# Mixing two attention distributions on TensorE instead of POOL

**Profile.** How to read it: one execution, slowest core, us unless ns; L and a number is a source line. 1 busy time by engine, 2 the same in 40 slices (tenths; PEclk the granted TensorE clock), 3 DMA queues, 4 the chain that set the end, 5 groups by cost and what they waited for, 6 DMA issues and landing times.

```text
span 200.8 us, 3474 instructions
## 1 busy us (share of the span) xinstructions
PE 160.3 (80%) x920; PEld 114.6 (57%) x923; DVE 170.9 (85%) x521; ACT 143.1 (71%) x294; POOL 135.0 (67%) x221
## 2 busy tenths in 40 slices
PE   6499997967853969794799893698859849978895
PEld 6345444523422537762647691694545749977794
DVE  3475899975999999999969999999999999998601
ACT  2163399696998588997569959768669778656840
POOL 2866588889766989893982927595563977636640
PEclk9999999999999999999669999799999997999999
DMA  4620000000000000000000000000000000000100
GB/s 131 190 71 2 3 2 0 0 2 2 0 0 2 3 2 0 5 15 0 13 2 2 16 0 13 0 5 2 28 13 0 2 0 16 15 0 18 41 16 26
DMA packets 6537, 3.29 MB, mean 16 GB/s; under 512 B 880, under 2 KB 6512, under 8 KB 6512
## 3 DMA queue, kind: packets, MB, share of 16 engines
q1 hardware_dynamic: 6512, 3.02, 5.3%
HBM read 1.97 MB, written 1.05 MB: 15 GB/s over the span
## 4 chain that ended last, share of the span: by engine, by line
DVE 46%; PE 20%; issue 15%; POOL 11%; ACT 4%; DMA 1%; DVEq 1%; ACTq 0%; POOLq 0%
DVE sg L937 5%; PE work L543 5%; DVE scores L899 5%; PE work L704 5%; DVE p_sparse L997 4%; DVE near L946 4%; DVE m L959 3%; DVE m L961 3%; PE work L565 3%; PE score L613 3%; DVE tanh_g L914 2%; PE work L664 2%; DVE tied L970 2%; DVE scores L1024 2%; ACT sg_skip L763 2%
## 5 line engine op out<-in xcount | busy, mean ns | idle before, releaser
L763 ACT ACTIVATE sg_skip<-scores,nthr 128x1024 bf16<-128x1024 f32 x32 | 36.6, 1146 | 8.5 <-POOL nthr_off L463 5.8
L613 PE MATMUL score<-kT,qT 128*128 128x512 f32 x64 | 32.0, 625 | 0.5 <-DVE scores L899 0.5
L704 PE MATMUL work<-vo,pT 128*128 128x128 f32 x256 | 32.2, 281 | 0.0
L793 ACT ACTIVATE pT<-work 128x512 f32<-128x512 f32 (+1 forms) x48 | 23.5, 524 | 10.7 <-PE work L543 7.4
L704 PEld LDWEIGHTS work<-vo,pT 128*128 128x128 f32 x256 | 31.0, 198 | 0.0
L493 POOL TENSOR_TENSOR p_sparse<-p_sparse,p_causal 128x128 f32<-128x128 f32 (+7 forms) x16 | 26.2, 1638 | 1.3
L997 DVE SCALAR_TENSOR_TENSOR p_sparse<-scores,tau 128x1024 f32<-128x1024 f32 x16 | 23.1, 1482 | 2.4 <-issue 1.7
L543 PE MATMUL work<-ident,p_sparse 128*128 128x128 f32 x128 | 19.4, 290 | 5.0 <-DVE mu_var L884 1.5
L899 DVE TENSOR_SCALAR_CACHE_REDUCE scores<-score 128x512 f32<-128x512 f32 (+3 forms) x44 | 21.9, 537 | 1.5 <-PE score L613 1.3
L946 DVE SCALAR_TENSOR_TENSOR near<-scores,nside,sg 128x1024 f32<-128x1024 f32 x16 | 22.5, 1440 | 0.0
L481 POOL TENSOR_SCALAR ratio<-zinv,zsum 128x2 f32<-128x2 f32 x16 | 4.2, 262 | 25.2 <-DVE zinv L1034 25.0
(11 more groups left out here) (140 smaller groups left out, 371.8 us busy)
## 6 DMA issues: line engine op xcount, KB each, us to landing
x_in<-L_attn_x_dram SPq DMA_DIRECT2D x4, 256.0 KB, 3.8
out_dram<-x_in SPq DMA_DIRECT2D x16, 64.0 KB, 1.5
wi_gate<-L_ffn_w_gate_dram SPq DMA_DIRECT2D x1, 192.0 KB, 2.6
wi_up<-L_ffn_w_up_dram SPq DMA_DIRECT2D x1, 192.0 KB, 2.7
wi_down<-L_ffn_w_down_dram SPq DMA_DIRECT2D x1, 192.0 KB, 3.6
w_in<-L_attn_Wk_dram SPq DMA_DIRECT2D x1, 64.0 KB, 2.7
w_in<-L_attn_Wq_dram SPq DMA_DIRECT2D x1, 64.0 KB, 2.4
w_in<-L_attn_Wv_dram SPq DMA_DIRECT2D x1, 64.0 KB, 2.1
```

The lines of the kernel that those rows point to most:

```text
L613: mm(score_bank[h][:, :], q, kT[:, b * S + h * HALF:b * S + (h + 1) * HALF], start=True, stop=True).then_inc(half_filled[h], 1)
L704: last = mm(bank("attend", t)[:, 0:D], pT[:, t % 2, k * P:(k + 1) * P], v, start=(k == TB), stop=(k == TB - 1))
L763: a_(dst, scores[:, t % XR, :], ACT.Sign, bias=nthr[:, r, row_tile(t):row_tile(t) + 1], scale=1.0, accum_out=signs[:, r, row_tile(t):row_t ...
L793: a_(pT[:, t % 2, n * CT * P:n * CT * P + w], bank("turn", t, n)[:, 0:w], ACT.Copy).then_inc(drain_sem("turn", t, n), 1)
```

**Timings so far.**

- median of 3 runs: 203.15 us (202.84 to 204.6)
- span of the profiled execution: 200.8 us
- PE busy: 160.3 us (80%)
- PEld busy: 114.6 us (57%)
- DVE busy: 170.9 us (85%)
- ACT busy: 143.1 us (71%)
- POOL busy: 135.0 us (67%)
- POOL, causal part times ratio (L492), 16 instructions: 14.8 us
- POOL, sum into the sparse part (L493), 16 instructions: 26.2 us
- PE, turning the sparse part (L543), 128 matmuls: 19.4 us
- the chain that ended last, by engine: DVE 46%, PE 20%, issue 15%, POOL 11%, ACT 4%

**Computes.**

```python
w_attn = softmax(where(causal, -inf, raw)) @ V
c_attn = softmax(Q @ Kc.T * scale) @ Vc            # Kc, Vc: means of 4 rows
top_vals, top_idx = top_k(raw, 64)
sparse = zeros_like(raw).at[bi, si, top_idx].set(top_vals)
s_attn = softmax(sparse) @ V
out = (w_attn + c_attn + s_attn) / 3.0
x = x + out @ Wo + bo + ffn(xn)
```

**Modification.**

`mix` is gone from POOL. POOL now makes, per tile, a diagonal matrix of the row ratios. In `turn`, each transpose of a sparse block that has a causal part stays open in PSUM, and a float matmul of the causal block with that diagonal is accumulated onto it. The buffer of two diagonals makes POOL's `ratios(t)` wait until both halves of tile t-2 are turned. The causal exponential of tile t now waits for the turning of tile t-3, no longer for its mixing. The order of the other stages is as it was.

```diff
@@ GPSIMD_ORDER: every mix,t is left out, nothing else is moved
+        ratio_diag = sb("ratio_diag", [P, 2, P])
...
-        mixed = sem("mixed")
+        diag_ready = sem("diag_ready")
...
                 chain(g.tensor_scalar(ratio[:, r, :], zinv[:, r, 0:2], zsum[:, r, 2:3], 1.0, ALU.mult, ALU.mult))
 
+                if t >= 2:
+                    await_fill(pool, "turn", t - 2, 0)
+                    await_fill(pool, "turn", t - 2, 1)
+                g.tensor_scalar(ratio_diag[:, t % 2, :], ident[:, :], ratio[:, r, 0:1], 1.0, ALU.mult,
+                                ALU.mult).then_inc(diag_ready, 1)
                 pc = p_comp[:, t % 3, :]
                 g.tensor_scalar(pc, pc, ratio[:, r, 1:2], 1.0, ALU.mult, ALU.mult).then_inc(comp_scaled, 1)
-
-            def mix(t):
-                r = row_tile(t)
-
-                w = causal_width(t)
-                pw, ps = p_causal[:, t % 3, 0:w], p_sparse[:, t % 4, 0:w]
-                pool.wait_ge(comp_scaled, t + 1)
-                chain(g.tensor_scalar(pw, pw, ratio[:, r, 0:1], 1.0, ALU.mult, ALU.mult))
-                g.tensor_tensor(ps, ps, pw, ALU.add).then_inc(mixed, 1)
...
                 if n == 2:
                     pe.wait_ge(comp_scaled, t + 1)
-                elif n * HALF < causal_width(t):
-                    pe.wait_ge(mixed, t + 1)
                 else:
                     pe.wait_ge(exp_sparse, t + 1)
+                    if n * HALF < causal_width(t):
+                        pe.wait_ge(exp_causal, t + 1)
+                        pe.wait_ge(diag_ready, t + 1)
                 acquire(pe, "turn", t, n)
                 for j in range(CC if n == 2 else CT):
-                    src = p_comp[:, t % 3, j * P:(j + 1) * P] if n == 2 else \
-                        p_sparse[:, t % 4, (n * CT + j) * P:(n * CT + j + 1) * P]
-                    last = turned(bank("turn", t, n)[:, j * P:(j + 1) * P], src)
+                    dst = bank("turn", t, n)[:, j * P:(j + 1) * P]
+                    if n == 2:
+                        last = turned(dst, p_comp[:, t % 3, j * P:(j + 1) * P])
+                        continue
+                    keys = slice((n * CT + j) * P, (n * CT + j + 1) * P)
+                    shared = keys.start < causal_width(t)
+                    last = mm(dst, p_sparse[:, t % 4, keys], ident[:], start=True, stop=not shared, is_transpose=True)
+                    if shared:
+                        last = mm(dst, p_causal[:, t % 3, keys], ratio_diag[:, t % 2, :], start=False, stop=True)
                 last.then_inc(fill_sem("turn", t, n), 1)
...
                 if which == 0:
                     if t >= 3:
-                        act.wait_ge(mixed, t - 2)
+                        await_fill(act, "turn", t - 3, 0)
+                        await_fill(act, "turn", t - 3, 1)
```

More of the change, by code:

```diff
@@ L94 @@
 xn16,3 comp_v,2 comp_v,3 q16,3 ratios,0 hidden,0,0 count,1,5 xb,0 xb,1 hidden,0,1 count,0,7 ratios,1
[L95 to L100, removed]
+hidden,0,2 count,1,6 muvar,3 q16,2 count,1,7 ratios,2 ratios,3 count,0,8 count,0,9 hidden,1,0
+count,0,10 xb,2 ratios,4 hidden,1,1 count,0,11 hidden,1,2 count,1,8 count,1,9 muvar,2
+ratios,5 count,0,12 count,1,10 count,1,11 xb,3 ratios,6 count,0,13 hidden,3,0 hidden,3,1
+count,1,12 count,1,13 count,0,14 ratios,7 ratios,8 hidden,3,2 hidden,2,0 count,0,15 ratios,9
+count,1,14 count,1,15 hidden,2,1 hidden,2,2 ratios,10 ratios,11 ratios,12
+ratios,13 ratios,14 ratios,15
 """
@@ L533, in _ @@
                    "comp_v": comp_v, "dequant": dequant, "hidden": hidden, "ln_stats": ln, "muvar": guess,
-                   "count": count, "ratios": ratios, "mix": mix, "xb": xb}
+                   "count": count, "ratios": ratios, "xb": xb}
             for stage, *a in parse(GPSIMD_ORDER)[0]:
```

**Outcome.** Faster: a run takes 3.0% less time than it did.

The changed kernel takes 197.56 us (median of 4 runs, 195.76 to 198.51) where the kernel before takes 203.24 us beside it: the ratio is 0.9703, with a 95% interval of 0.9638 to 0.9768. It is faster by 3.0%, or 5.7 us. The profiled executions have spans of 196.5 us and 200.8 us.

What follows compares the result with a forecast made beforehand. The prediction took VectorE, partly held by POOL's mixing, to set the pace where the change acts. It summed 203.15 - 8 (VectorE relief) + 5 (products) + 0.2 (end) to about 200.4 us and predicted 200.5 us, range 194 to 208.

Steps and rivals of the forecast that it cites:

- VectorE sets the pace and is held while POOL runs: From 130 to 183 us the chain of waits is nearly all VectorE, whose busy time is partly lost beside POOL's mixing.
- The two overlaps: Two VectorE operations beside POOL mixing sums, a two-element one and a 128x128 mask, said to cost 1.9 and 2.1 us.
- The size of that relief: Mixing leaving POOL takes an estimated 0.6 us each off VectorE over 14 tiles ahead of the tail, so 8 us.
- mixing's latency lies mostly off the path: POOL's latency between the reciprocal and the turning, about 3 us a tile, goes, but mostly off the path.
- The diagonals: On POOL, the change adds a diagonal, estimated at 0.4 us a tile, while removing mixing's 41.0 us over 16 tiles.
- The cost of the products: On TensorE, 72 more float products at 0.244 us make 17.6 us; 5 us come through as VectorE waiting.
- The last stretch: In the last 15 us, the last three tiles' 7 blocks add 1.7 us against 1.5 us of TensorE idle gaps closed.
- The way to a slower kernel: TensorE bounds the middle, half of 17.6 us comes through, VectorE's relief becomes waiting: about 208 us; slower by over 1%, 0.30.

**Why the prediction was right in direction and too small.**

The main cause of the 5.7 us is that POOL's mixing no longer holds up VectorE. The same two operations, put back on POOL with a result that nothing reads, took the kernel from 197.56 back to 204.9 us and VectorE's busy time from 150.9 to 162.1 us. With POOL filled up to its old busy time (134.1 us, before 135.0) by operations of two elements, the kernel took 197.49 us and VectorE was busy for 151.9 us.

The forecast was 200.5 us, 2.7 us below before, the sum of 8 us of relief for VectorE, 5 us of cost on TensorE and 0.2 us at the end; the time came out 197.56 us, inside the stated range but with twice the gain. Point by point:

- **That VectorE sets the pace and is held while POOL runs: right in the main.** The two overlaps it rested on are two elements in 2.00 us and a mask in 2.37 us. With the two POOL operations put back, the two elements took 2.06 us again and the mask up to 1.24 us; with the products left out as well, the mask took up to 2.46 us. That the chain from 130 to 183 us is nearly all VectorE was read too strongly: of its 53 us VectorE has 33.9, TensorE 10.5 and ScalarE 2.7. The Trainium skill, page "SBUF — State Buffer", section "Who interferes with whom", says that VectorE and GpSimd share one pair of SBUF ports as an exclusive lock, for VectorE operations with two SBUF inputs or in a two-port mode, and that the second to issue blocks until the first has finished. The trace agrees: the operations held longest have two inputs in SBUF or are `tensor_scalar` ones, and the short ones end within 0.15 us of POOL's, while taking 128x512 scores out of PSUM took 0.68 us at the mean both before and after.
- **The size of that relief, 0.6 us a tile and 8 us in all: the step that failed.** The hold by the two mixing operations adds up to 19.7 us in the trace before, 1.2 us a tile, and VectorE's busy time fell by 20.0 us. In time, the two operations put back cost 13.7 us in a kernel without the products and 7.3 us in one with them, though they then held VectorE for only 12.9 and 11.1 us. The estimate was drawn from two instances and a guess at how often they occur. The grouped rows of before had the answer: the mask's mean was 514 ns where its median was 280 ns, and the sign flips' mean was 812 ns where their least was 473 ns.
- **That mixing's latency lies mostly off the path, so that the sum had nothing for it: open.** With the wait for mixing gone, the two operations still on POOL and no products, the kernel took 200.8 us against 203.54 us. That these 2.7 us are latency is not shown, since VectorE was also busy for 4.8 us less. The diagonals, estimated at 0.4 us a tile, took 0.5 us of POOL's time.
- **The cost of the products, 17.6 us of work of which 5 come through: the work nearly right, the share too small.** The work was 15.8 us, at 0.22 us a block in place of 0.244. Of this 10.4 us came through, where VectorE was free. With VectorE still held only 4.0 us did, close to the 5 forecast. That a freed VectorE leaves TensorE less idle time to hide the work in fits this and is argued; VectorE was also held for less when the products came. The two terms were sized as if each were alone.
- **The last stretch, 1.7 us more against 1.5 us of gaps closed: half wrong.** From the start of the last tile's mask to the end took 12.9 us before (187.9 to 200.8) and 14.1 us after (182.4 to 196.5): 1.2 us more in place of 0.2. The 14 instructions of the 7 blocks came, about 1.5 us at 0.22 us a block. The gaps were not there to close: in the last 15 us before, TensorE was idle for only 0.7 us until its last product.
- **The way to a slower kernel, with TensorE as the bound of the middle: its mechanism happened.** TensorE was busy over 9.8 of every 10 us from 115 us until the last tiles. It limited the gain and did not undo it, since VectorE's relief was larger than what TensorE took back. The 208 us given for it do not follow from its parts: half of 17.6 us on 203.15 us with no relief left is 212 us.

The outcome can be split into three steps. Taking away the wait for mixing, with two long operations kept on POOL and no products, gave -2.7 us. Taking the long operations off POOL gave -13.7 us, and adding the products +10.4 us. These are steps between the same two ends, so that they add up to -6.0 us is no test of the shares; the changed kernel's own comparison gave -5.7. The forecast had 0, -8 and +5.2. Its two main terms were both too small, and in this order their errors nearly cancel (-3.3 against -2.8): that the time lay inside the range is in part luck. With the last two steps in the other order they are +4.0 for the products and -7.3 for the relief, near the forecast ones, and the 2.7 us that the sum had at nothing are again what is missing. What is shown in either order is the size of VectorE's hold, 19.7 us in place of 8. How much of the 2.7 us belongs to it stays open.

**What to carry to other kernels.**

Where one engine paces a stretch, compare the mean of each of its operations with the median or the least of the same shape before counting what it would gain. A mean far above them can be time lost to a neighbour, and here it was: it came back when the long operations were taken off POOL. Operations of two elements in their place did not hold VectorE; mixing itself, cut into short pieces, was not run. When a change moves work onto another engine and also frees the pacing one, size the two together, since the same products cost 4.0 us while VectorE was held and 10.4 us once it was free.

**What the runs showed of the hardware beyond that.**

The hold works both ways. With the two mixing operations put back on POOL, a POOL operation on 128x1 elements took 1.23 us when VectorE had begun a long one first, and 0.27 us when it had not (timeline):

```profile
115.39 1.27 DVE L964 SCALAR_TENSOR_TENSOR near<-scores,nside,sg 128x1024 f32<-128x1024 f32 x1
115.57 1.23 POOL L477 TENSOR_SCALAR nthr_off<-nslope,nthr 128x1 f32<-128x1 f32 x1
...
125.94 0.27 POOL L477 TENSOR_SCALAR nthr_off<-nslope,nthr 128x1 f32<-128x1 f32 x1
```

A float32 transpose of a 128x128 block is one instruction at a pace of 0.11 us; a float32 product of the same size is two at 0.22 us together. The Trainium skill, page "TensorE: Matmul & The Clock Gate", section "Terms", calls the transpose mode four times faster for float32; at this size the traces show a factor of two, and the sizing here goes by them.
